# A state-space scan on one Trainium2 core: inputs from diagonals on TensorE, C rows by broadcast DMA, and a four-tile sum over the states

## The chip, the cores and the metric

One core of a Trainium2 chip runs a chain of four layers on 8 sequences of 256 tokens with 128 features. The metric is the device time of the whole program in microseconds. The engines work side by side and meet through semaphores: TensorE (matrix products into PSUM; PE for its products and PEld for its weight loads in the profile), VectorE (DVE), ScalarE (ACT), GpSimd (POOL, which reads and writes SBUF only here) and SyncE (SP, which issues transfers).

## The reference

Layers 0, 1 and 3 are attention layers with a conditioned output and are the same in both kernels. Layer 2 is a Mamba block, and the change lies in it:

```python
dA = jnp.exp(dt_t[:, :, None] * A)
h = h * dA + (dt_t * u_t)[:, :, None] * B_t[:, None, :]
y = jnp.einsum('bdn,bn->bd', h, C_t)
```

This runs over 256 tokens for 8 sequences, 256 channels (two chunks of 128 partitions) and 16 states. B and C are 16 rows each per token, the same for all channels. Afterwards `y = (y + u * D_param) * silu(z)`, an output projection, and `x = x + gate * y`.

## The kernel before

All data are held with the channel or feature on the partition. The stage ahead of the scan (`mamba_tensor`, `mamba_scalar`, `mamba_vector`, `mamba_gpsimd`) works on two halves of 1024 tokens and makes `u`, `zs` = silu(z), `dt` and `dtu` = dt * u. It also makes B and C: TensorE projects them (L659, with weights `xbc3` that repeat the 32 rows at partitions 0, 64 and 96), ScalarE writes their leading bf16 part (`leading_parts`), and VectorE writes two further bf16 parts (`below_leading` L791, `other_parts` L796 and L798), so that a bf16 product with the 0/1 matrix `sel` can restore them in fp32 accuracy.

The scan (`mamba_scan`) has 64 steps: 4 quarters of the tokens (two sequences each) times 16 states. A step covers both channel chunks, a tile of 128x1024. In step t:

- TensorE spreads one row of B over the partitions into `Pbb` (L894) and one row of C into `Pcb` (L900), 512 columns each.
- VectorE multiplies `dtu` by `Pbb` into `bu` (L985); in every fourth step ScalarE copies `Pbb` to SBUF (L962) and GpSimd makes the product instead (L1035).
- ScalarE writes the decay `dA` = exp(dt * A) into PSUM in two activations of 512 columns (L953), and copies `Pcb` to `cs` (L966).
- VectorE runs the recurrence (`tensor_tensor_scan`, L996) from `dA` and `bu` into `hst`.
- GpSimd multiplies `hst` by `cs` into `hc` (L1045); the last step's product is VectorE's (L1024).
- TensorE adds `hc` into `Py` by a product with the identity, 512 columns per chunk in fp32 (L905), two steps late.

After a quarter, VectorE multiplies `Py` by silu(z) (L1001), TensorE projects (L919), VectorE adds into `xT` (L1007), and TensorE opens the next sum with `u * D_param` (L913). The order of each engine's instructions is written out by hand; every wait is for a semaphore count. `bu`, `hst`, `hc` and `cs` are rings of four, `dA` a ring of two. An fp32 product leaves two records on TensorE and two weight loads.

Of the kernel before, what the change touches and what calls it, by code (L numbers as in the profile page):

```python
# [13 lines left out]
CH = DI // 128  # L14
HEADS = (8, 16, 16)
# [22 lines left out]
def cond_seq_kernel(nc, a_x, a_cond, a_w0, a_w1, a_w2, a_dtp, a_cols, a_rows, a_keep0, a_mask1, a_keep3,  # L38
# [5 lines left out]
    with ctx:  # L44
# [71 lines left out]
        bc = sb("bc", [128, N], bf16, keep2)  # L116
        sel = sb("sel", [128, 2 * NS, 128], bf16, keep2)
# [22 lines left out]
        def pair(n, shape, dt_=f32):  # L140
# [9 lines left out]
                 "bc1", "r1", "bc2", "bc3", "dtr", "dtrc", "dtp", "clamp", "eab", "lab", "fresh",  # L150
                 "sel0", "sel1", "sel", "pad", "skipw", "acoef", "ea", "xbc")
        s_mamba = {n: sem(f"m_{n}", front) for n in mamba_steps}
        s_dt, s_dtu = sem("m_dt", front), sem("m_dtu", front)
        xbc3 = sb("xbc3", [D, CH * 128], f32, front)
        sel0, sel1 = sb("sel0", [128, 2 * NS], f32, front), sb("sel1", [128, 2 * NS], f32, front)
# [460 lines left out]
        def mamba_tensor(pe):  # L616
# [31 lines left out]
            def from_u(h, c):  # L648
# [3 lines left out]
                for k in range(0, NH, BANK):  # L652
                    for c2 in range(CH):
# [4 lines left out]
                        else:  # L658
                            last = pe.matmul(Pb[h][:, k:k + BANK], xbc3[:, c2 * 128:(c2 + 1) * 128], uk,  # L659
# [3 lines left out]
            def dt_projection(h, c):  # L663
                if c == 0:
                    pe.wait_ge(s["dtrc"], h + 1)
                else:
                    pe.wait_ge(s["r1"], h + 1)
                wide(P[h][c], dtp[:, c * 128:(c + 1) * 128], dtr[h]).then_inc(s["dtp"], 1)

            pe.wait_ge(s["xbc"], 3 * CH)  # L670
# [13 lines left out]
        def mamba_scalar(act):  # L684
# [37 lines left out]
            def leading_parts(h):  # L722

                act.wait_ge(s["bcp"], h + 1)
                act.activation(bc[:, toks(h)], Pb[h][:, :], ACT.Copy).then_inc(s["bc1"], 1)
# [19 lines left out]
            leading_parts(0)  # L745
# [10 lines left out]
            leading_parts(1)  # L756
# [3 lines left out]
        def mamba_vector(dve):  # L760
# [3 lines left out]
            dve.tensor_tensor(sel0[:, :], ident[:, 0:2 * NS], ident[:, 64:64 + 2 * NS], ALU.add).then_inc(s["sel0"], 1)  # L764
            dve.wait_ge(s["sel0"], 1)
            dve.tensor_tensor(sel1[:, :], sel0[:, :], ident[:, 96:96 + 2 * NS], ALU.add).then_inc(s["sel1"], 1)
# [20 lines left out]
            def below_leading(h):  # L787

                k = h + 1
                dve.wait_ge(s["bc1"], k)  # L790
                dve.tensor_tensor(tmp[h][64:128, :], Pb[h][64:128, :], bc[64:128, toks(h)], ALU.subtract).then_inc(s["r1"], 1)  # L791

            def other_parts(h):
                k = h + 1
                dve.wait_ge(s["r1"], k)
                dve.tensor_copy(bc[64:128, toks(h)], tmp[h][64:128, :]).then_inc(s["bc2"], 1)  # L796
                dve.wait_ge(s["bc2"], k)
# [923 lines left out]
```

## Time and profile before

| | us |
|---|---|
| median of 3 runs | 586.58 (582.36 to 587.15) |
| profiled execution, device time | 592.37 |
| profiled execution, first to last instruction (span) | 590.6 |
| scan stage within the span, 169.9 to 389.4 | 219.5 |
| its end after the last scan instruction | 9.7 |

The profiled execution is 1.0% above the median of the runs. Its span lies 1.8 us under its own device time. Times in the views are us from the start of the span; a group's row gives its total busy time, the mean of one instruction in ns, and the idle time of the engine in front of it with what ended that idle time. A window's row gives the window, its length, the busy us (and count of instructions begun) of PE, PEld, DVE, ACT and POOL, the granted clock as a share of 2.4 GHz, the busy share of the DMA engines, and GB/s. A timeline row gives start, us, engine, line, operation and how many instructions it merges.

### The profile page before, as it was taken

To read this page: it belongs to the slowest core of one execution; us is meant where nothing else is said; L and a number is where in the kernel's file an instruction comes from. 1 tells how busy PE (TensorE), PEld (TensorE's weight loads), DVE (VectorE), ACT (ScalarE), POOL (GpSimd) and SP (SyncE) were. 2 spreads that over 40 slices of the span, in tenths; PEclk is the share of its full clock that TensorE was granted. 3 is DMA by queue.
4 is the path that set the end of the run, shared out by engine and by line. 5 is a ranking of instruction groups with operands and counts; after the bars stand their busy time and mean duration, and the time that the engine had idled before them with its cause. 6 is when DMAs were issued, how large, how long until landed. Compare 5 with 4: busy or idle time off the path is not lost. (4 is left out here: it accounts for less than half of the span.)

```text
span 590.6 us, 6836 instructions
## 1 busy us (share of the span) xinstructions
PE 487.0 (82%) x2227; PEld 229.6 (39%) x2227; DVE 428.2 (73%) x524; ACT 332.6 (56%) x493; POOL 253.9 (43%) x189
## 2 busy tenths in 40 slices
PE   4998999988947777977788788787599999989975
PEld 2585377533312222322233232234145455545531
DVE  2573484374689989899999999947675787878513
ACT  3547654886457655566566666347034555556736
POOL 2321110540129999699889979759000000000000
PEclk9999999899958998899999999999555997989988
DMA  3300000000000000000000000004511122211001
GB/s 111 138 1 2 0 1 0 2 0 0 0 1 1 0 1 0 1 0 1 1 1 0 1 0 2 0 0 133 147 53 52 33 56 52 52 39 56 3 0 72
DMA packets 12223, 14.94 MB, mean 25 GB/s; under 512 B 2481, under 2 KB 9505, under 8 KB 12066
## 3 DMA queue, kind: packets, MB, share of 16 engines
q1 hardware_dynamic: 8442, 11.64, 6.8%
q10 hardware_dynamic: 3752, 2.93, 1.7%
q8 instruction: 16, 0.26, 0.2%
q14 instruction: 13, 0.11, 0.1%
HBM read 9.94 MB, written 4.19 MB: 24 GB/s over the span
## 5 line engine op out<-in xcount | busy, mean ns | idle before, releaser
L1045 POOL TENSOR_TENSOR hc<-hst,cs 128x1024 f32<-128x1024 f32 x63 | 147.2, 2358 | 21.9 <-DVE hst L996 15.4
L996 DVE TENSOR_TENSOR_SCAN hst<-dA,bu 128x1024 f32<-128x1024 f32 x64 | 144.8, 2280 | 2.2 <-ACT dA L953 2.2
L905 PE MATMUL Py<-hc,ident 128*128 128x512 f32 x256 | 124.7, 614 | 10.7 <-POOL hc L1045 10.7
L953 ACT ACTIVATE dA<-dt,acoef 128x512 f32<-128x512 f32 x128 | 83.2, 683 | 42.0 <-DVE hst L996 38.3
L1453 DVE TENSOR_REDUCE mx<-S 128x2 f32<-128x512 f32 x128 | 84.6, 685 | 28.5 <-PE S L1315 27.0
L1434 ACT ACTIVATE E<-S 128x1024 f32<-128x1024 f32 x64 | 65.3, 1024 | 66.8 <-PE S L1383 66.7
L905 PEld LDWEIGHTS Py<-hc,ident 128*128 128x128 f32 x256 | 48.3, 194 | 61.3 <-issue 36.4
L1315 PE MATMUL S<-kst,qst 67*128 67x256 bf16 x256 | 59.1, 321 | 8.5 <-DMA kst<-k_parts 7.0
L985 DVE TENSOR_TENSOR bu<-dtu,Pbb 128x1024 f32<-128x1024 f32 x48 | 57.6, 1201 | 5.9 <-PE Pbb L894 5.9
L1383 PE MATMUL S<-qst,kst 99*128 99x256 bf16 x256 | 54.6, 304 | 6.3 <-DMA qst<-nmT 6.3
L966 ACT ACTIVATE cs<-Pcb 128x512 f32<-128x512 f32 x64 | 37.9, 591 | 37.9 <-PE Pcb L900 27.7
L894 PE MATMUL Pbb<-bc,sel 128*128 128x512 bf16 x64 | 25.6, 400 | 40.4 <-DVE bu L985 32.0
L1298 POOL COPY vs<-vc 128x256 f32 (+1 forms) x8 | 3.2, 402 | 124.8 <-PE PV L1340 124.3
L1340 PE MATMUL PV<-E,vs 128*32 128x256 f32 x512 | 45.7, 440 | 2.2 <-ACT E L1434 2.2
L1035 POOL TENSOR_TENSOR bu<-dtu,bs 128x1024 f32<-128x1024 f32 x16 | 37.8, 2362 | 5.0 <-ACT bs L962 5.0
L894 PEld LDWEIGHTS Pbb<-bc,sel 128*128 128x128 bf16 x64 | 6.3, 98 | 78.7 <-DVE bu L985 64.3
L1315 PEld LDWEIGHTS S<-kst,qst 67*128 67x128 bf16 x256 | 22.4, 108 | 36.7 <-DVE mx L1453 16.6
L1383 PEld LDWEIGHTS S<-qst,kst 99*128 99x128 bf16 x256 | 25.1, 108 | 19.8 <-ACT E L1434 11.7
L900 PE MATMUL Pcb<-bc,sel 128*128 128x512 bf16 x64 | 25.1, 393 | 0.1
L606 POOL TENSOR_TENSOR dtu<-dt,u 128x1024 f32<-128x1024 f32 x4 | 9.4, 2355 | 32.6 <-DVE dt L807 32.6
L599 POOL TENSOR_TENSOR zs<-zs,rq 128x1024 f32<-128x1024 f32 x4 | 7.8, 1951 | 36.0 <-DVE rq L547 35.9
L1340 PEld LDWEIGHTS PV<-E,vs 128*32 128x32 f32 x512 | 11.2, 115 | 18.3 <-issue 10.7
(249 smaller groups left out, 717.0 us busy)
## 6 DMA issues: line engine op xcount, KB each, us to landing
w<-a_w SPq DMA_DIRECT2D x1, 1396.0 KB, 6.0
qst<-q_parts SPq DMA_DIRECT2D x14, 96.0 KB
kst<-k_parts SPq DMA_DIRECT2D x14, 96.0 KB
xT<-a_x SPq DMA_DIRECT2D x2, 512.0 KB, 6.5
out<-xT SPq DMA_DIRECT2D x4, 256.0 KB, 2.0
qst<-q_parts SPq DMA_DIRECT2D x14, 64.0 KB
kst<-k_parts SPq DMA_DIRECT2D x14, 64.0 KB
q_parts<-qpart SPq DMA_DIRECT2D x3, 256.0 KB, 2.3
```

The lines of the kernel that those rows point to most:

```text
L905: last = pe.matmul(Py[:, c * BANK:(c + 1) * BANK], ident[:, :], hc[t % RING][:, c * BANK:(c + 1) * BANK], start=False, stop=True, skip_gro ...
L953: act.activation(dA[t % 2][:, c * BANK:(c + 1) * BANK], dt[c][:, q * BANK:(q + 1) * BANK], ACT.Exp, scale=acoef[:, c * NS + n:c * NS + n + ...
L966: act.activation(cs[t % RING][:, :], Pcb[:, :], ACT.Copy).then_inc(s_ccopy, 1)
L985: dve.tensor_tensor(both(bu[t % RING]), of_quarter(dtu_all, t // NS), over_chunks(Pbb), ALU.mult).then_inc(s_bu, 1)
L996: dve.tensor_tensor_scan(hst[t % RING][:, :], dA[t % 2][:, :], bu[t % RING][:, :], 0.0, ALU.mult, ALU.add).then_inc(s_h, 1)
L1035: pool.tensor_tensor(both(bu[t % RING]), of_quarter(dtu_all, t // NS), over_chunks(bs[k % 2]), ALU.mult).then_inc(s_pbu, 1)
L1045: pool.tensor_tensor(both(hc[t % RING]), both(hst[t % RING]), over_chunks(cs[t % RING]), ALU.mult).then_inc(s_hc, 1)
L1315: last = pe.matmul(S1[h % 2][:, nt, :], qst[p][0:KMAX, h, nt * 128:(nt + 1) * 128], kst[p][0:KMAX, h, :], start=True, stop=True)
L1340: last = pe.matmul(PV[32 * g:32 * g + VW, st % 2, :], vs[p][:, mt, 4 * st + g, :], E[st % 2][:, g, mt, :], start=(mt == 0), stop=(mt == 1))
L1383: last = pe.matmul(S2[j % 2][:, i, mt, :], kst[p][0:KEXP, h, mt * 128:(mt + 1) * 128], qst[p][0:KEXP, h, :], start=True, stop=True)
L1434: act.activation(E[st % 2][:, 2 * (j % 2):2 * (j % 2) + 2, :, :], S2[j % 2][:, :, :, :], ACT.Exp).then_inc(s_e, 1)
L1453: dve.tensor_reduce(mx[:, h, :], S1[h % 2][:, :, :], AX.X, ALU.max).then_inc(s_mx, 1)
```

## The change

The scan keeps 64 steps, but a step is now one sequence, one group of four states and one channel chunk (8 sequences x 4 groups x 2 chunks), again 128x1024 elements.

- **Inputs.** For each sequence, TensorE transposes `dtu` so that tokens lie on the partitions and projects B into the same layout (`prepare`, four transposes of 128x128 and four products with 16 columns); ScalarE copies both out of PSUM (`out_of_psum`, 544 columns); VectorE writes 32 diagonal blocks of 64x64 with the values of B (`diagonals`, 2048 elements in each partition, both operands in SBUF). A step's input is then eight products with 64 rows, 128 output partitions and 128 columns (two states), in two parts of four. In each part the upper and the lower 64 partitions work on different PSUM banks. The recurrence reads this input straight from PSUM, a ring of three tiles that `prepare` uses too; `dA` is now in SBUF, a ring of three, written in four activations of 256 columns.
- **C.** Its rows go to a DRAM tensor (`c_rows`, two small transfers, the second after the second half's projection), and SyncE brings four rows at a time back, broadcast to 128 partitions (`cs`, 512 KB each, one per two steps, a ring of three).
- **Sum.** `hc` of a step is added by eight products of 64x64 with 256 columns. Even states go straight (tiles 0,0 and 1,1 of the array, into `Py`), odd states crosswise (tiles 0,1 and 1,0, into `Pz`). At the end of each sequence ScalarE copies `Pz` out (`odd_out`), and one product with the half-swapping matrix `swapped` adds it to `Py` (`odd_states`, 512 columns).
- **After a sequence** (8 times instead of 4 per quarter, at half the size): silu(z), projection into `Pz`, addition to `xT`, opening of the next sum. GpSimd no longer makes any input; it multiplies all 64 steps. The three-part split of B and C, `xbc3`, `sel` and their copies are gone; `unit` and `swapped` are new small tiles.

The core of the diff:

```diff
-            below_leading(0)
-            other_parts(0)
...
-            below_leading(1)
             clamp(1, 0)
             softplus(0, 1)
             clamp(1, 1)
-            other_parts(1)
...
+                RING, HRING, DRING, BANKS = 4, 5, 3, 3
+                hst, hc, dA, cs = ring("hst", RING, WIDE), ring("hc", HRING, WIDE), ring("dA", DRING, WIDE), ring("cs", CRING, WIDE)
...
+                    if k == 3 and b + 1 < B:
+                        FILLS.append(("prep", b + 1))
+                    FILLS.append(("step", t))
...
+                        src = c_rows[b, g * FOUR_N:(g + 1) * FOUR_N, :].rearrange("n t -> (n t)").unsqueeze(0)
+                        sp.dma_start(cs[k % CRING][:, :], src.to_broadcast([128, WIDE])).then_inc(s_c[k % CRING], 16)
...
+                    def banks_free(what):
+                        f = AT[what]
+                        if f >= BANKS:
+                            kind, i = FILLS[f - BANKS]
+                            if kind == "step":
+                                pe.wait_ge(s_h, i + 1)
+                            else:
+                                pe.wait_ge(s_turned, i + 1)
...
+                    def prepare(b):
+                        to = banks_of(("prep", b))
+                        banks_free(("prep", b))
+                        if b == BH:
+                            pe.wait_ge(s_dtu, CH)
+                        for i in range(TB):
+                            n = slice(b * T + i * 128, b * T + (i + 1) * 128)
+                            for c in range(CH):
+                                pe.transpose(to[:, i * DI + c * 128:i * DI + (c + 1) * 128], dtu[c][:, n], ident[:, :])
+                        for i in range(TB):
+                            n = slice(b * T + i * 128, b * T + (i + 1) * 128)
+                            at = TB * DI + i * NS
+                            for c in range(CH):
+                                last = pe.matmul(to[:, at:at + NS], u[c][:, n], mat("xbc", c, 2 * NS)[:, 0:NS],
+                                                 start=(c == 0), stop=(c == CH - 1), skip_group_check=True)
+                        last.then_inc(s_prep, 1)
...
+                    def inputs(t, part):
+                        b, g, c = of_step(t)
+                        to = banks_of(("step", t))
+                        if part == 0:
+                            banks_free(("step", t))
+                            if t % PER_BATCH == 0:
+                                pe.wait_ge(s_diag, b + 1)
+                        else:
+                            pe.wait_ge(s_half, 2 * (t + 1))
+                        by_state = to[:, :].rearrange("p (n t) -> p n t", t=T)
+                        for i in range(TB):
+                            for r in range(2):
+                                half = (part + r) % 2
+                                rows_ = slice(r * SUB, (r + 1) * SUB)
+                                at = i * 128 + r * SUB
+                                n = slice(g * FOUR_N + 2 * half, g * FOUR_N + 2 * half + 2)
+                                ins = pe.matmul(by_state[:, 2 * half:2 * half + 2, at:at + SUB],
+                                                turned[b % 2][rows_, i * DI + c * 128:i * DI + (c + 1) * 128],
+                                                diag[b % 2][rows_, i, n, :], start=True, stop=True, skip_group_check=True)
+                                if i == TB - 1:
+                                    ins.then_inc(s_half if part == 0 else s_bu, 1)
...
+                        for n in range(FOUR_N):
+                            for r in range(2):
+                                rows_ = slice(r * SUB, (r + 1) * SUB)
+                                o = r if n % 2 == 0 else 1 - r
+                                to = (Py, Pz)[n % 2][o * SUB:(o + 1) * SUB, c * T:(c + 1) * T]
+                                ins = pe.matmul(to, ident[rows_, rows_], hc[t % HRING][rows_, n * T:(n + 1) * T],
+                                                start=(t % PER_BATCH == 0 and n == 1), stop=True, skip_group_check=True)
+                                if n >= 2:
+                                    ins.then_inc(s_y, 1)
...
+                    def odd_states(b):
+                        pe.wait_ge(s_yout, b + 1)
+                        pe.matmul(Py[:, :], swapped[:, :], odd[:, :], start=False, stop=True, skip_group_check=True).then_inc(s_yall, 1)
...
+                        ahead = t + LAG
+                        if ahead < STEPS:
+                            before = AT[("step", ahead)] - 1
+                            if FILLS[before][0] == "prep":
+                                prepare(FILLS[before][1])
+                            inputs(ahead, 0)
+                        if b and k == 2:
+                            odd_states(b - 1)
+                        elif b and k == 3:
+                            output_projection(b - 1)
+                            open_sum(b)
+                        elif b and k == 4:
+                            for late in range(t - 4, t - 1):
+                                add_up(late)
+                        elif t >= LAG:
+                            add_up(t - LAG)
+                        if ahead < STEPS:
+                            inputs(ahead, 1)
...
+                        if t >= DRING:
+                            act.wait_ge(s_h, t - DRING + 1)
...
+                    out_of_psum(0)
                     for t in range(STEPS):
+                        b, k = divmod(t, PER_BATCH)
+                        decay(t)
+                        if k == 2 and b + 1 < B:
+                            out_of_psum(b + 1)
+                        if k == 3 and b:
+                            odd_out(b - 1)
+                    odd_out(B - 1)
...
+                        dve.tensor_tensor(diag[b % 2][:, :, :, :].rearrange("p i n s -> p (i n) s"),
+                                          unit[:, :].unsqueeze(1).to_broadcast([128, TB * NS, SUB]),
+                                          of_b.unsqueeze(2).to_broadcast([128, TB * NS, SUB]), ALU.mult).then_inc(s_diag, 1)
...
+                    diagonals(0)
                     for t in range(STEPS):
+                        b, k = divmod(t, PER_BATCH)
                         scan(t)
+                        if k == 2 and b:
+                            times_silu_z(b - 1)
+                        if k == 4 and b + 1 < B:
+                            diagonals(b + 1)
+                        if k == 3 and b:
+                            into_x(b - 1)
+                    times_silu_z(B - 1)
+                    into_x(B - 1)
...
+                        if t >= HRING:
+                            pool.wait_ge(s_y, TILES4 * (t - HRING + 1))
+                        pool.tensor_tensor(hc[t % HRING][:, :], hst[t % RING][:, :], cs[k % CRING][:, :], ALU.mult).then_inc(s_hc, 1)
...
+                    for h in two:
+                        sp.wait_ge(s_mamba["bc1"], h + 1)
+                        sp.dma_start(c_rows[h * BH:(h + 1) * BH].rearrange("b n t -> n b t"),
+                                     bcrow[NS:2 * NS, toks(h)].rearrange("n (b t) -> n b t", t=T)).then_inc(s_mamba["crow"], 16)
+                    sp.wait_ge(s_mamba["crow"], 16 * HALVES)
```

## Rows read from the trace of the kernel before

**Rows 1.** Profile page: busy time by engine
```profile
PE 487.0 (82%) x2227; PEld 229.6 (39%) x2227; DVE 428.2 (73%) x524; ACT 332.6 (56%) x493; POOL 253.9 (43%) x189
```

**Rows 2.** Windows: scan stage, its regular steps and its start
```profile
169.90:389.40 219.50, 170.91 (x416) 64.56 (x416) 205.66 (x125) 127.04 (x208) 188.48 (x83) 0.96 0.00 1
182.00:228.00 46.00, 34.76 (x83) 12.36 (x83) 43.81 (x27) 27.03 (x46) 45.85 (x22) 0.95 0.00 0
170.00:176.00 6.00, 5.11 (x8) 1.67 (x8) 4.64 (x3) 3.51 (x6) 0.00 (x0) 0.50 0.01 3
```

**Rows 3.** Groups of instructions: busy us, mean ns, idle before it, its releaser
```profile
L1045 POOL TENSOR_TENSOR hc<-hst,cs 128x1024 f32<-128x1024 f32 x63 | 147.2, 2358 | 21.9 <-DVE hst L996 15.4 <-issue 5.2 <-PE Py L905 1.3
L996 DVE TENSOR_TENSOR_SCAN hst<-dA,bu 128x1024 f32<-128x1024 f32 x64 | 144.8, 2280 | 2.2 <-ACT dA L953 2.2
L905 PE MATMUL Py<-hc,ident 128*128 128x512 f32 x256 | 124.7, 614 | 10.7 <-POOL hc L1045 10.7
L953 ACT ACTIVATE dA<-dt,acoef 128x512 f32<-128x512 f32 x128 | 83.2, 683 | 42.0 <-DVE hst L996 38.3 <-PEq L1593 3.6
...
L985 DVE TENSOR_TENSOR bu<-dtu,Pbb 128x1024 f32<-128x1024 f32 x48 | 57.6, 1201 | 5.9 <-PE Pbb L894 5.9
...
L962 ACT ACTIVATE bs<-Pbb 128x512 f32<-128x512 f32 x16 | 9.5, 596 | 3.4 <-PE Pbb L894 2.9
...
L1007 DVE SCALAR_TENSOR_TENSOR xT<-Py,gate,xT 128x256 f32<-128x256 f32 x8 | 3.4, 470 | 2.1 <-PE Py L919 2.1
...
L1216 DVE TENSOR_TENSOR az<-aPa,arstd 128x512 f32<-128x512 f32 x4 | 2.8, 692 | 4.8 <-ACT arstd L1195 4.8
```

**Rows 4.** Timeline of TensorE around one set of four column tiles in the softmax
```profile
500.52 0.38 PE L1383 MATMUL S<-qst,kst 99*128 99x256 bf16 x2
500.83 0.64 PE L1340 MATMUL PV<-E,vs 128*32 128x256 f32 x8
501.41 0.39 PE L1315 MATMUL S<-kst,qst 67*128 67x256 bf16 x2
500.83 0.16 PEld L1340 LDWEIGHTS PV<-E,vs 128*32 128x32 f32 x8 [0.21 <-ACT E L1434]
```

**Rows 5.** TensorE timeline and groups: full-array fp32 products
```profile
38.85 1.91 PE L424 MATMUL Pb<-ident,zs 128*128 128x128 f32 x16
...
212.24 1.98 PE L905 MATMUL Py<-hc,ident 128*128 128x512 f32 x4 [2.19 <-POOL hc L1045]
...
L202 PE MATMUL Pb<-semb,w 128*128 128x8 f32 x36 | 4.6, 255 | 0.0
```

**Rows 6.** Timeline of ScalarE: 256-column activations with a scale column
```profile
56.43 4.04 ACT L507 ACTIVATE dt<-z,film_t,film_s 128x256 f32<-128x256 f32 x8
```

**Rows 7.** Timeline of the end of the scan: GpSimd, then VectorE
```profile
376.75 4.65 POOL L1045 TENSOR_TENSOR hc<-hst,cs 128x1024 f32<-128x1024 f32 x2
...
379.70 2.78 DVE L1024 TENSOR_TENSOR hc<-hst,cs 128x1024 f32<-128x1024 f32 x1
...
388.49 0.88 DVE L1007 SCALAR_TENSOR_TENSOR xT<-Py,gate,xT 128x256 f32<-128x256 f32 x2 [2.08 <-PE Py L919]
```

**Rows 8.** Timeline of VectorE over the last projections and the first scan
```profile
159.12 1.23 DVE L791 TENSOR_TENSOR tmp<-Pb,bc 64x1024 f32<-64x1024 f32 x1 [1.76 <-ACT bc L725]
...
164.07 1.76 DVE L796 CAST bc<-tmp 64x1024 bf16<-64x1024 f32 x1
165.87 1.22 DVE L798 TENSOR_TENSOR bc<-tmp,bc 32x1024 bf16<-32x1024 f32 x1
...
168.33 1.28 DVE L807 SCALAR_TENSOR_TENSOR dt<-Pb,cols,dt 128x1024 f32<-128x1024 f32 x1
...
173.61 2.28 DVE L996 TENSOR_TENSOR_SCAN hst<-dA,bu 128x1024 f32<-128x1024 f32 x1
```

**Rows 9.** Issues of transfers: KB each and median us to landing
```profile
xT<-a_x SPq DMA_DIRECT2D x2, 512.0 KB, 6.5
...
w<-a_w SPq DMA_DIRECT2D x1, 512.0 KB, 3.5
```

More of the change, by code:

```diff
@@ L866, in mamba_scan @@
-                Py = ps("Py", [128, WIDE], f32, on)
-                def both(tile):
-                    return tile[:, :].rearrange("p (c t) -> p c t", c=CH)
-                def over_chunks(tile):
-                    return tile[:, :].unsqueeze(1).to_broadcast([128, CH, BANK])
-                def of_quarter(tile, q):
-                    return tile[:, :, q * BANK:(q + 1) * BANK]
-                def on_pool(t):
-                    return t % 4 == 3
-                def inputs(t, pool):
-                    return sum(on_pool(k) == pool for k in range(t + 1))
@@ L885, in mamba_scan @@
-                block = on.enter_context(nc.Block())
+                RING, HRING, DRING, BANKS = 4, 5, 3, 3
+                hst, hc, dA, cs = ring("hst", RING, WIDE), ring("hc", HRING, WIDE), ring("dA", DRING, WIDE), ring("cs", CRING, WIDE)
+                turned = ring("turned", 2, TB * (DI + NS))
+                diag = [sb(f"diag{p}", [128, TB, NS, SUB], f32, on) for p in range(2)]
+                bu = [ps(f"bu{p}", [128, WIDE], f32, on) for p in range(BANKS)]
+                Py, Pz = ps("Py", [128, CH * T], f32, on), ps("Pz", [128, CH * T], f32, on)
@@ new lines, in mamba_scan, with banks_of, _ @@
+                AT = {what: f for f, what in enumerate(FILLS)}
+                def banks_of(what):
+                    return bu[AT[what] % BANKS]
+                block = on.enter_context(nc.Block())
+                @block.sync
+                def _(sp):
+                    for k in range(B * GROUPS_N):
+                        b, g = divmod(k, GROUPS_N)
+                        if k >= CRING:
+                            sp.wait_ge(s_hc, CH * (k - CRING + 1))
+                        src = c_rows[b, g * FOUR_N:(g + 1) * FOUR_N, :].rearrange("n t -> (n t)").unsqueeze(0)
+                        sp.dma_start(cs[k % CRING][:, :], src.to_broadcast([128, WIDE])).then_inc(s_c[k % CRING], 16)
+                    for p in range(CRING):
+                        sp.wait_ge(s_c[p], 16 * len(range(p, B * GROUPS_N, CRING)))
@@ L1011, in _ @@
+                    diagonals(0)
                     for t in range(STEPS):
[L1012 to L1014 removed]
+                        b, k = divmod(t, PER_BATCH)
                         scan(t)
[L1016 to L1020 removed]
```

261 lines of the change are left out of this document (100 added, 161 removed).

## The prediction

> **What bounds the kernel now.** I read the page first, for the busy shares of the whole program; they average four layers and decide nothing [rows 1]. So I cut out the scan with the windows. The stage takes 219.5 us for 64 steps, 3.43 us a step. In its regular steps, 46 us without a change of quarter, VectorE is busy 43.8 us and GpSimd 45.85, TensorE only 34.8 and ScalarE 27.0 [rows 2]. The groups say with what: per step VectorE runs a recurrence of 2.28 us and three quarters of an input product of 1.20, 3.18 in all; GpSimd runs 1.25 products of 2.36, 2.95 in all [rows 3]. Recurrence and input product overlap a little at their edges, so both engines need about 2.95 to 3.1 us a step. The two bound the scan together, and 64 such steps are 190 us; the other 30 us are the start, three changes of quarter and the end. The change must be read against both engines.
>
> **What leaves the stage.** All 48 input products on VectorE (48 x 1.20 = 57.6 us) and all 16 on GpSimd (16 x 2.36 = 37.8) [rows 3]. The floor becomes the recurrence, 64 x 2.28 = 146 us, and the C product, 64 x 2.36 = 151. I take the same 2.28 with the input in PSUM and `dA` in SBUF: before, one operand of the two was in PSUM as well, only the other one.
>
> **What VectorE gets.** Per sequence: silu(z) over 512 columns, 0.69 (the 512-column product of L1216); addition to `xT`, 0.47 (L1007) [rows 3]; and `diagonals`, 2048 elements. From 0.69 for 512 and 1.20 for 1024 an element costs 1.0 ns, so 2.2 us. Sum 8 x 2.28 + 0.69 + 0.47 + 2.2 = 21.6 us a sequence, 173 us for eight.
>
> Both operands of `diagonals` lie in SBUF. At the end of the scan stands the one such instruction of before: L1024 took 2.78 us where a product of its size takes 1.20, and it ended 1.08 us after GpSimd's last product did (379.70 + 2.78 against 376.75 + 4.65) [rows 7]. So the two engines exclude each other there. In the new order GpSimd is idle when `diagonals` issues, since a step and the addition to `xT` give it 2.75 us for its 2.36. VectorE goes first and GpSimd waits 2.2 us, which its slack absorbs: 8 x 2.36 + 2.2 = 21.1 a sequence. If it went the other way, VectorE would wait up to 2.36 us, 17 us over seven sequences; I take 0 and keep 17 for the range.
> The Trainium skill, SBUF — State Buffer, "Who interferes with whom", states this: a VectorE instruction with two SBUF inputs and a GpSimd instruction that reads SBUF block each other fully, the second to issue waiting. By this rule, the trace agrees.
>
> **What TensorE gets** decides the forecast. No row shows products in row tiles, so the prices come from neighbours. An fp32 product leaves two records. Sixteen records of 128 columns take 1.91 us, 0.11 each, and with only 8 columns a record still takes 0.128 of busy time (4.6 / 36), so the weight load sets this floor; a record of 512 columns takes 0.43 (four in 1.98) and one of 256 half, 0.215 [rows 5]. Four fp32 products in four column tiles, eight records of 256 columns, took 0.64 us in all, where one after another they would take 1.72 [rows 4]. Tiles do run side by side.
> - One part of the inputs: eight records in two row tiles. Side by side 4 x 0.11 and the first load, 0.55 us; one after another 0.99. I take 0.55, because the four column tiles, the nearest row, ran fully abreast, loads too (eight in 0.16 us).
> - The sum of a step: sixteen records of 256 columns, four abreast: 4 x 0.215 + 0.05 = 0.92; two abreast 1.8. Before: 1.72.
> - Going from one tile shape to another: the gap ahead of the column tiles is 0.10 us (500.52 + 2 x 0.107 to 500.83), behind them at most 0.15 [rows 4]. Two such changes a step, 0.1 each; bounds 0 and 0.3.
> - Per step 0.55 + 0.92 + 0.55 + 0.2 = 2.2 us, against 34.8 busy us for some 15.5 steps before, 2.25 [rows 2].
> - Per sequence: `prepare`, eight products at 0.22 and a load, 1.9; `odd_states`, projection and opening, 0.97 each; three more changes of shape, 0.3: 5.1 us. Sum 8 x 2.2 + 5.1 = 22.9 us, 183 for eight.
>
> The Trainium skill, TensorEngine Tiling (Array Packing), "Key Properties", speaks against this change: a change of tiling mode drains TensorE. The trace bears it out as the gap above. The page gives no price; by the gap's two ends 16 changes a sequence cost 1.6 to 2.4 us.
>
> **ScalarE**: four activations of 256 columns. Eight with a scale column took 4.04 us, 0.49 apart [rows 6]; from L953's 0.68 for 512 columns one would expect 0.45. So 1.8 to 2.1 a step plus 0.65 twice a sequence for the PSUM copies (L962: 0.60 for 512 columns) [rows 3]: at most 18 us a sequence. It stays hidden; `dA` is three steps deep.
>
> **DMA**: 512 KB each two steps, 5.5 to 6 us. Transfers of that size landed in 3.5 and 6.5 us (the latter with a second one in flight) [rows 9], and the ring issues each four steps ahead. I take 0. SyncE has nothing behind its waits for GpSimd. In the stage ahead the two small transfers of C end while VectorE still works.
>
> **The new wait.** At each sequence change k = 2, VectorE's `times_silu_z` stands behind the recurrence of that step and in front of the next. It needs `odd_states`, and on TensorE that is queued behind the first part of the inputs two steps ahead, which needs the bank that this very recurrence reads. So after the recurrence ends: hand-over 0.15, part 0.55, change 0.1, `odd_states` 0.97, its tail into PSUM 0.17, hand-over 0.15: 2.1 us of idle VectorE, and some 0.4 more because TensorE comes late from `prepare` and the sums. I take 2.5. `prepare` itself fits, as it needs the previous recurrence only.
> Hence per sequence VectorE 21.6 + 2.5 = 24.1 us against TensorE's 22.9: they nearly balance, and VectorE's line with its wait sets the pace.
>
> **The sum of the stage.** First recurrence: `prepare` at the half clock that the start shows (0.50, [rows 2]) 3.8, copy 0.65, `diagonals` 2.2, three parts at the half clock 3.3, hand-overs 0.6: 10.5 us after the start, where it was 3.7 (173.61 - 169.9) [rows 8]. Recurrences 145.9. Seven `diagonals` 15.4. Seven times 0.69 + 0.47 = 8.1. Seven waits 17.5. End: C product 2.5, sum 1.25, copy 0.8, `odd_states` 1.4, silu(z) 0.85, projection 1.3, addition 0.6: 8.7. Together 206 us, against 219.5: 13.5 us less.
> Ahead of the stage VectorE loses L791, L796 and L798 of the second half, 1.23 + 1.76 + 1.22 = 4.2 us between 159.1 and 169.6 [rows 8]. ScalarE's exp and log for the last chunk then come last: its clamp at 162.3 to 163.6, exp and log 2.2, last VectorE step 1.3, so 167.1 in place of 169.6. I take 2.5; bounds 0 and 4.2.
> 592.4 - 13.5 - 2.5 = 576.4 us for the profiled execution, 1.0% above the median of the runs as before; for the median 586.6 - 16 = 570.6, rounded to 571.
>
> **The rivals.**
> 1. Row tiles do not run side by side (or their weight loads take turns). Then each part costs 0.99, a step 0.88 more, TensorE 22.9 + 7.0 = 29.9 us a sequence, which it alone sets: 8 x 29.9 + start and end 14 = 253 us, 34 more than before; with the 2.5 ahead, 618 us, slower. TensorE sets the pace as soon as a part takes over 0.65 us, and the change loses from 0.75 on. For it: no row shows row tiles, and the load floor is already the cost. Against it: the eight column-tile loads within 0.16 us [rows 4]. 0.13.
> 2. TensorE is the bound by a little: changes of shape at 0.2 to 0.3, parts at 0.65. Then 22.9 + 16 x 0.1 + 16 x 0.1 = 26.1 us a sequence, about 2 over my 24.1: 16 us more, 587, no change. For it: TensorE has only 1.2 us of slack a sequence. 0.12.
> 3. The sum is only two abreast: 8 x 0.9 more, 30 us a sequence: 618. [rows 4] speak against it; with rival 1 as well the scan would be some 55 us longer still. 0.04.
> The Trainium skill, TensorE: Matmul & The Clock Gate, "The mechanism", says a weight load overlaps running products only where the row groups differ; tiles of the same rows would then take turns, as in this rival. The four column tiles share all rows and did not.
> 4. The broadcast takes over 6 us a transfer: at 7, 32 x 7 + 10 = 234, 599 us. 0.03.
> 5. TensorE falls to the half clock while in small tiles; every term of its 22.9 doubles: above 700 us. It is busier than before, where it held 0.95 [rows 2]. 0.02.
> The change would not do what it says only as in rivals 1 and 3.
>
> **How the numbers follow.** My forecast has 0.66: 571, and with the unknown terms at their ends 561 (4.2 ahead, waits of 1.5, a start of 8) to 584 (parts 0.6, hand-overs 0.2, a blocked VectorE now and then). Rival 2 adds 581 to 594. Range 560 to 594, which holds 0.78. A measurement of this kernel can tell about 1%, 6 us; the three runs spread 0.8%. Faster by over 1%: my forecast and the cheap edge of rival 2, 0.69. Within 1%: 0.11. Slower: rivals 1, 3, 4, 5, 0.20.
>
> **What would show it.** Right: VectorE about 90% busy in the scan with one gap of 2 to 3 us a sequence, ahead of `times_silu_z`; first recurrence some 10 us after the stage's start; TensorE's records of `inputs` in pairs that start together; `bu` never awaited in regular steps. Wrong: VectorE waiting for `inputs` in each step (rivals 1 and 2), pairs that start 0.11 us apart (rival 1), GpSimd waiting for transfers (rival 4), `diagonals` well over 2.2 us (the port).

## The result, and the profile after

The changed kernel took 560.24 us (median of 4 runs, 554.39 to 568.32) against 586.87 for the kernel before on the same chip (582.36 to 591.05): ratio 0.951, interval 0.940 to 0.963. The forecast was 571, range 560 to 594; at 0.951 of the 586.6 from which it started the change gives 558, faster than the range. The profiled execution took 560.11 us, its span 558.4. The same kernel on a second chip gave 565.45 (median of 6 runs, 555.99 to 569.03) against 590.17, 0.958, so that 560 to 565 is what it takes. Both kernels have slower executions now and then, and all ratios with an interval leave those out, so that they need not be the quotient of the two medians beside them.

The page after, and the windows of the stage, of one sequence with its change, and of the start (from, to and length, then busy us and instructions of TensorE, its weight loads, VectorE, ScalarE and GpSimd, then granted clock, DMA share, GB/s); they answer to [rows 1, 2]:

```profile
PE 489.5 (88%) x4035; PEld 289.8 (52%) x4035; DVE 381.6 (68%) x482; ACT 321.4 (58%) x557; POOL 227.7 (41%) x166
```
```profile
166.70:363.60 196.90, 180.66 (x2224) 128.22 (x2224) 166.85 (x88) 115.81 (x272) 167.50 (x68) 0.95 0.26 87
...
238.50:261.10 22.60, 21.71 (x284) 15.52 (x280) 20.74 (x12) 14.53 (x34) 20.57 (x9) 1.00 0.26 94
166.70:172.70 6.00, 2.92 (x14) 2.85 (x16) 2.29 (x1) 3.32 (x9) 0.00 (x0) 0.50 0.81 257
```

The stage is 196.9 us long, where it was 219.5. In one sequence TensorE is busy 21.7 us of 22.6, VectorE 20.7, GpSimd 20.6. Busy shares alone would name TensorE as the bound; the next views and the experiments say otherwise.

Groups of instructions after, with the idle time ahead of them; they answer to [rows 3]:

```profile
L1100 POOL TENSOR_TENSOR hc<-hst,cs 128x1024 f32<-128x1024 f32 x64 | 160.6, 2542 | 24.8 <-DVE hst L1062 24.0
L1062 DVE TENSOR_TENSOR_SCAN hst<-dA,bu 128x1024 f32<-128x1024 f32 x64 | 141.9, 2267 | 5.9 <-PE bu L935 4.6
...
L935 PE MATMUL bu<-diag,turned 64*128 64x128 f32 x1024 | 82.0, 297 | 9.8 <-DVE hst L1062 6.6
...
L963 PE MATMUL Py<-hc,ident 64*64 64x256 f32 x512 | 66.7, 389 | 4.2 <-POOL hc L1100 4.2
L963 PE MATMUL Pz<-hc,ident 64*64 64x256 f32 x512 | 66.7, 389 | 0.0
...
cs<-c_rows SPq DMA_DIRECT2D x32, 512.0 KB, 3.6
```

VectorE waited for the inputs (`bu`) 4.6 us in the whole stage, 3.1 of them at its start. TensorE waits for VectorE instead. The inputs: 1024 records in 82.0 us of busy time, 0.64 for a part of eight; in turn they would take 0.11 each, 0.9 a part. The sum: 1024 records of 256 columns in 66.7 us, 1.04 a step.

Now a sequence change on VectorE, from the timeline after (start, length, engine, line, and in brackets the idle time ahead with its releaser):

```profile
249.29 2.26 DVE L1062 TENSOR_TENSOR_SCAN hst<-dA,bu 128x1024 f32<-128x1024 f32 x1
253.42 0.69 DVE L1070 TENSOR_TENSOR u<-Py,zs 128x512 f32<-128x512 f32 x1 [1.86 <-PE Py L970]
254.03 2.28 DVE L1062 TENSOR_TENSOR_SCAN hst<-dA,bu 128x1024 f32<-128x1024 f32 x1
256.22 0.46 DVE L1076 SCALAR_TENSOR_TENSOR xT<-Pz,gate,xT 128x256 f32<-128x256 f32 x1
...
258.79 2.27 DVE L1053 TENSOR_TENSOR diag<-unit,turned 128x2048 f32<-128x2048 f32 x1
260.97 13.17 DVE L1062 TENSOR_TENSOR_SCAN hst<-dA,bu 128x1024 f32<-128x1024 f32 x6
276.00 0.69 DVE L1070 TENSOR_TENSOR u<-Py,zs 128x512 f32<-128x512 f32 x1 [1.86 <-PE Py L970]
```

One sequence is 276.00 - 253.42 = 22.58 us, and VectorE has a single gap in it, ahead of silu(z), as forecast. The six recurrences take 13.17 us in all, not 6 x 2.28 = 13.7: they start 2.178 apart. Each instruction on VectorE starts 0.09 to 0.10 us before the record of the one ahead ends (254.03 + 2.28 = 256.31, next at 256.22). Summed by starts: 8 x 2.178 + 0.61 + 0.38 + 2.2 + a gap of 1.95 = 22.6.

TensorE at the same place; of the sum's sixteen records, which four tiles share, the first and last two for `Py` stand here:

```profile
249.43 0.71 PE L935 MATMUL bu<-diag,turned 64*128 64x128 f32 x8 [0.58 <-DVE hst L1062]
250.08 0.43 PE L963 MATMUL Py<-hc,ident 64*64 64x256 f32 x2
...
250.77 0.38 PE L963 MATMUL Py<-hc,ident 64*64 64x256 f32 x2
...
251.10 1.23 PE L935 MATMUL bu<-diag,turned 64*128 64x128 f32 x16
252.25 1.12 PE L970 MATMUL Py<-odd,swapped 128*128 128x512 f32 x2
```

A sum and the change of shape behind it take 251.10 - 250.08 = 1.02 us, the first part of the inputs and the change behind it 0.65, and both parts in one go 1.1 to 1.15: 2.1 to 2.2 a step. `odd_states` follows the part that had to wait for the recurrence ending at 251.55, and ends at 253.37; VectorE's silu(z) starts 0.05 later.

### The profile page after: what moved, and what is told of

Its sections match the earlier page's. It is cut to its first block and busy times, and to the rows that moved or that the text cites. A ratio compares the mean times of both kernels' runs of the same rounds, so it can differ in the third digit from the quotient of the medians.

```text
span 558.4 us, 10388 instructions
## 1 busy us (share of the span) xinstructions
PE 489.5 (88%) x4035; PEld 289.8 (52%) x4035; DVE 381.6 (68%) x482; ACT 321.4 (58%) x557; POOL 227.7 (41%) x166
## 5 line engine op out<-in xcount | busy, mean ns | idle before, releaser
L1100 POOL TENSOR_TENSOR hc<-hst,cs 128x1024 f32<-128x1024 f32 x64 | 160.6, 2542 | 24.8 <-DVE hst L1062 24.0
L1020 ACT ACTIVATE dA<-dt,acoef 128x256 f32<-128x256 f32 x256 | 107.7, 497 | 40.7 <-DVE hst L1062 40.7
L935 PE MATMUL bu<-diag,turned 64*128 64x128 f32 x1024 | 82.0, 297 | 9.8 <-DVE hst L1062 6.6
L935 PEld LDWEIGHTS bu<-diag,turned 64*128 64x128 f32 x1024 | 66.9, 193 | 38.6 <-issue 26.4
L963 PE MATMUL Py<-hc,ident 64*64 64x256 f32 x512 | 66.7, 389 | 4.2 <-POOL hc L1100 4.2
L963 PE MATMUL Pz<-hc,ident 64*64 64x256 f32 x512 | 66.7, 389 | 0.0
L963 PEld LDWEIGHTS Py<-hc,ident 64*64 64x64 f32 x512 | 31.7, 133 | 21.2 <-POOL hc L1100 5.7
L963 PEld LDWEIGHTS Pz<-hc,ident 64*64 64x64 f32 x512 | 31.7, 133 | 0.0
L1053 DVE TENSOR_TENSOR diag<-unit,turned 128x2048 f32<-128x2048 f32 x8 | 18.7, 2340 | 3.6 <-ACT turned L1028 3.6
L1028 ACT ACTIVATE turned<-bu 128x544 f32<-128x544 f32 x8 | 5.0, 623 | 26.7 <-PE bu L913 26.7
```

What stands on the lines that cost most here:

```text
L935: ins = pe.matmul(by_state[:, 2 * half:2 * half + 2, at:at + SUB], turned[b % 2][rows_, i * DI + c * 128:i * DI + (c + 1) * 128], diag[b % ...
L963: ins = pe.matmul(to, ident[rows_, rows_], hc[t % HRING][rows_, n * T:(n + 1) * T], start=(t % PER_BATCH == 0 and n == 1), stop=True, skip ...
L1020: act.activation(dA[t % DRING][:, n * T:(n + 1) * T], dt[c][:, toks_of(b)], ACT.Exp, scale=acoef[:, at:at + 1]).then_inc(s_dA, 1)
L1053: dve.tensor_tensor(diag[b % 2][:, :, :, :].rearrange("p i n s -> p (i n) s"), unit[:, :].unsqueeze(1).to_broadcast([128, TB * NS, SUB]), ...
L1100: pool.tensor_tensor(hc[t % HRING][:, :], hst[t % RING][:, :], cs[k % CRING][:, :], ALU.mult).then_inc(s_hc, 1)
```

## The experiments

Two theories stood at first. **Theory 1**: VectorE's line sets the pace, with its one wait for `odd_states`. **Theory 2**: TensorE sets it, 95% busy, and that wait only passes its lateness on. "Period" is one sequence in the steady part, "stage" the scan from its first instruction to the last addition to `xT`, both of the profiled execution. Where two times stand side by side ("568.72 against 589.91"), the second is the median of the kernel before on the same chip. Where only one execution was made, its time says little, and the period and the stage carry the reading.

**1. silu(z) a step later.** silu(z), the addition to `xT`, the projection and the late sums each move one step down.

```
-  if k == 2 and b: times_silu_z(b - 1)
-  if k == 4 and b + 1 < B: diagonals(b + 1)
-  if k == 3 and b: into_x(b - 1)
+  if k == 3 and b: times_silu_z(b - 1)
+  if k == 4 and b: into_x(b - 1)
+  if k == 4 and b + 1 < B: diagonals(b + 1)
```
TensorE: `output_projection` and `open_sum` at k == 4 instead of 3, the late `add_up` at 5 instead of 4.

> The product with silu(z), the addition to x, the projection and the opening all come one step later, so that VectorE no longer stands still behind the third recurrence of a sequence; TensorE does the same work. In the changed kernel a sequence takes 22.6 us. Theory 1, VectorE with its wait of 1.86 us sets the pace: 20.7 us a sequence, scan stage 13 us shorter. Theory 2, TensorE (own work about 22.3 to 22.5 us a sequence) is the bound as well: 22.3 to 22.6 us, stage shorter by 0 to 2 us, and the wait turns up in front of other recurrences.

Measured: 568.72 against 589.91, ratio 0.965 (0.954 to 0.977); period 23.18, stage 199.8. Neither theory. The gap is gone, and something else came. VectorE, then GpSimd:

```profile
232.88 2.28 DVE L1064 TENSOR_TENSOR_SCAN hst<-dA,bu 128x1024 f32<-128x1024 f32 x1
235.07 0.46 DVE L1078 SCALAR_TENSOR_TENSOR xT<-Pz,gate,xT 128x256 f32<-128x256 f32 x1
235.45 4.34 DVE L1055 TENSOR_TENSOR diag<-unit,turned 128x2048 f32<-128x2048 f32 x1
...
235.29 2.36 POOL L1102 TENSOR_TENSOR hc<-hst,cs 128x1024 f32<-128x1024 f32 x1
```

`diagonals` now starts at 235.45, 0.29 us behind the recurrence's end (232.88 + 2.28 = 235.16), since the addition to `xT` got in between, and GpSimd's product of that very recurrence starts at 235.29, 0.16 earlier. `diagonals` then takes 4.34 us in place of 2.27 and ends 2.14 after GpSimd does: it did nothing while GpSimd worked. The 2.07 us lost are more than the 1.95 won, and a wait of 0.39 ahead of the fourth recurrence comes on top.

**2. Half of the sum.** Of the four states of a step only the first two are added up; the output lacks half of the states.

```
-  for n in range(FOUR_N):
+  for n in range(2):
```

> Leaves out the addition of two of each four states (the output lacks them): TensorE has 0.43 us less in each step, 3.4 us a sequence, all other engines and all waits stay. Theory 1, VectorE with its wait: 22.3 to 22.6 us a sequence, as in the changed kernel. Theory 2, TensorE alone is the bound and VectorE's wait only its lateness: about 20.7 us.

Measured: 567.62 (one execution), stage 198.4, period 22.58. The gap ahead of silu(z) stays:

```profile
252.95 0.69 DVE L1069 TENSOR_TENSOR u<-Py,zs 128x512 f32<-128x512 f32 x1 [1.86 <-PE Py L969]
```
```profile
251.14 0.72 PE L935 MATMUL bu<-diag,turned 64*128 64x128 f32 x8 [0.23 <-DVE hst L1061]
251.79 1.13 PE L969 MATMUL Py<-odd,swapped 128*128 128x512 f32 x2
```

TensorE now stands idle 0.23 us before the recurrence frees its bank, and the gap is 1.86 us as before: it is the hand-over chain (recurrence, part, `odd_states`, silu(z)), with nothing of TensorE's lateness in it. Theory 1 holds for the changed kernel. (The granted clock was 0.85 in a part of this run, with two longer sequences, 24.07 and 23.66; the rows shown are from a stretch at 1.00.)

**3. Both together** (edits 1 and 2; the output lacks half of the states).

> Both edits together (the output lacks half of the states). Theory 1: 20.7 us a sequence, as with the later silu(z) alone. Theory 2, both bound: only both edits together reach 20.7 us; the later silu(z) alone stays above 22.

Measured: 563.99 (one execution), stage 199.1, periods 21.7 to 24.5: the blocked `diagonals`, 4.29 us, hide what it was to show, and the granted clock fell to 0.50 within the longest sequence (270.7 to 274.0). Inconclusive.

**4. The sum on the full array.** Four full-array products with the identity straight into `Py`, no exchange of halves.

```
-  for r in range(2): ... to = (Py, Pz)[n % 2][o * SUB:(o + 1) * SUB, ...]
-      pe.matmul(to, ident[rows_, rows_], hc[...][rows_, ...])
+  pe.matmul(Py[:, c * T:(c + 1) * T], ident[:, :], hc[t % HRING][:, n * T:(n + 1) * T])
```
`odd_states` and its copy fall away.

> Undoes the four tiles: each step is added by four products with the full identity, 256 columns each, all straight into Py, without the crosswise states, their copy and their product. TensorE gets 0.86 us more in each step and 1.1 less a sequence. Tiles worth what the records say: TensorE at about 28 us a sequence, stage near 240 us, the whole near 603 us, slower than the kernel before. Rival, TensorE has slack enough that the tiles matter little: 24 us a sequence, stage near 208.

Measured: 592.65 against 589.91, ratio 1.007 (0.995 to 1.019); stage 227.6, period 27.4. TensorE's timeline, and the window of a sequence:

```profile
257.98 1.16 PE L935 MATMUL bu<-diag,turned 64*128 64x128 f32 x16
259.07 1.99 PE L959 MATMUL Py<-hc,ident 128*128 128x256 f32 x8
260.99 0.72 PE L935 MATMUL bu<-diag,turned 64*128 64x128 f32 x8
```
```profile
216.00:239.00 23.00, 23.00 (x174) 18.79 (x174) 17.48 (x9) 10.10 (x24) 18.62 (x8) 1.00 0.26 91
```

The sum takes 260.99 - 259.07 = 1.92 us in place of 1.02, and recurrences start 3.016 us apart, TensorE's 1.92 + 1.09. Its window is full. Here TensorE is the bound, and this is what rivals 1 to 3 would have looked like. The stage is 12 us shorter than the 240 expected: the period came out at 27.4 in place of 28, and the last sequences are shorter (25.8 and 21.5). The four tiles are worth 30.7 us of the stage; without them the change gains nothing.

**5. The order of the row tiles.** All products of one row tile, then all of the other: `for r in range(2): for i in range(TB)` in place of the reverse.

> The changed kernel with the four products of each input part in another order: both products of the lower row tile first, then both of the upper. If each row tile has its own queue, the order does not matter: a part stays at 0.55 us, a sequence at 22.6 us. If TensorE starts products strictly in order, only the middle two overlap: a part takes 0.75 to 1.0 us, TensorE 25.5 to 30 us a sequence and sets the pace.

Measured: 562.69 (one execution), period 22.63, stage 198.9. The groups of the inputs:

```profile
L935 PE MATMUL bu<-diag,turned 64*128 64x128 f32 x1024 | 86.1, 300 | 6.7 <-DVE hst L1062 3.4
```

0.67 us a part against 0.64. The single records still start in pairs, 13 ns apart (7 ns in the changed kernel, the next pair 112 ns on). The tiles run side by side however they are interleaved in the program. The Trainium skill, TensorE: Matmul & The Clock Gate, "The mechanism", would let a weight load overlap only where the row groups differ. Loads of the sum's four tiles, two of them on the same rows, start within 20 ns in the changed kernel, and the next four loads begin 0.05 us later (250.13 behind 250.08), while the four products of the first set, 0.43 us each, still run; by this rule the trace disagrees.

**6. The kernel before with the leading parts of B and C alone** (the second and third bfloat16 part are left out, so its output differs): it takes away what the change removes ahead of the stage and nothing else (one wait of TensorE's that these instructions released is for ScalarE's copy instead).

```
-  below_leading(0); other_parts(0)
...
-  below_leading(1)
-  other_parts(1)
```

> The kernel before without the second and third bf16 parts of B and C (four VectorE instructions for each half go; their partitions hold the leading part, so the output differs). My sum gives 2.5 us less ahead of the scan (start at about 167.4 in place of 169.9), nothing else. Rival: it is hidden behind ScalarE's exponentials, 0 to 1 us.

Measured: 585.42 against 590.17, ratio 1.002 (0.997 to 1.007). ScalarE ahead of the stage:

```profile
159.06 1.01 ACT L725 ACTIVATE bc<-Pb 128x1024 bf16<-128x1024 f32 x1
...
168.28 1.30 ACT L949 ACTIVATE dA<-dt,acoef 128x512 f32<-128x512 f32 x2 [1.61 <-PEq L1589]
```

From the copy of B and C to the stage 9.2 us; before 11.8 (158.08 to 169.90), in the changed kernel 9.1. The 2.6 us are there, and too small for the whole time to show.

**7. `diagonals` first.** Edit 1, with `diagonals` ahead of `into_x` at k == 4.

> As the kernel with the later silu(z), but at the fifth step of a sequence VectorE makes the diagonals ahead of the addition to x, so that it issues them in the moment in which the recurrence ends, when GpSimd stands idle. Theory 3, the two-SBUF-operand product and GpSimd's product exclude each other and the one that issues first goes first: diagonals 2.3 us again in place of 4.34, GpSimd's product behind it 4.3 us, a sequence 21.1 us in place of 23.2, stage about 186 us. Rival, the 4.34 us come from something else in the later order (a late operand): they stay, a sequence 23 us.

Measured: 563.31 against 590.17, ratio 0.964 (0.957 to 0.972); period 22.29, stage 196.5. VectorE, then GpSimd:

```profile
253.04 2.29 DVE L1064 TENSOR_TENSOR_SCAN hst<-dA,bu 128x1024 f32<-128x1024 f32 x1 [1.23 <-ACT dA L1022]
...
258.01 2.27 DVE L1055 TENSOR_TENSOR diag<-unit,turned 128x2048 f32<-128x2048 f32 x1
...
258.23 4.26 POOL L1102 TENSOR_TENSOR hc<-hst,cs 128x1024 f32<-128x1024 f32 x1 [0.41 <-issue]
```

The swap of two lines turns the lock around: `diagonals` 2.27, GpSimd 4.26 in place of 2.36. The Trainium skill, SBUF — State Buffer, "Who interferes with whom", says that the later issuer waits and that issue order decides; by this rule the two traces agree, 4.34 against 2.27 us. But a new wait stands ahead of the fourth recurrence, 1.23 us, put down to ScalarE, so that the period is 22.29 and not the 21.1 expected, and the stage 196.5, not 186.

**8, 9. ScalarE's copy later; and the inputs ahead of the late sums.** Edit 7, plus

```
-  if k == 2 and b + 1 < B: out_of_psum(b + 1)
+  if k == 3 and b + 1 < B: out_of_psum(b + 1)
```
alone (the first text), and with the second part of the inputs ahead of the late `add_up` at k == 5 as well (the second).

> The same with ScalarE's copy moved alone. The decay's 1.2 us go; the 0.2 us ahead of the eighth recurrence, where TensorE stands behind the addition to x, stay: 21.1 to 21.5 us a sequence.

> As the kernel with the diagonals first, and two waits more taken away: ScalarE copies the transposed inputs out of PSUM behind the decay of the fourth step instead of ahead of it (that decay was late by 1.2 us in each sequence), and TensorE makes the second input part of the sixth step ahead of the four late additions. Theory: VectorE then never waits in a sequence, 8 x 2.18 + 0.58 + 0.39 + 2.2 = 20.6 us; GpSimd needs 8 x 2.34 + 2.2 = 20.9, so 20.9 to 21.2 us a sequence in place of 22.3, stage about 187 us, the whole 8 to 10 us below the changed kernel. Rival: TensorE's own work of 22.3 us a sequence now sets the pace and it stays at 22.3.

Measured, copy alone: 562.47 (one execution), period 22.29, stage 196.4; nothing gained. The row reads

```profile
252.28 2.29 DVE L1064 TENSOR_TENSOR_SCAN hst<-dA,bu 128x1024 f32<-128x1024 f32 x1 [1.23 <-issue]
```

The gap is as long, only the label of ScalarE is gone: two releasers came at the same time, and the label named one. The other was the second part of the inputs: TensorE starts the run of input products that ends in it 0.85 us ahead of this recurrence in experiment 7 (252.19, then 253.04) and 0.84 us ahead of it here (251.44, then 252.28). With both edits: 558.38 against 590.38, ratio 0.947 (0.943 to 0.952), period 21.85, stage 191.8, and

```profile
252.05 2.29 DVE L1065 TENSOR_TENSOR_SCAN hst<-dA,bu 128x1024 f32<-128x1024 f32 x1 [1.12 <-issue]
```

VectorE still waits ahead of the fourth recurrence, so neither the 20.9 to 21.2 us of the theory nor the 22.3 of the rival came. This is the best version: its stage is 5.0 to 5.9 us shorter than that of the changed kernel's two profiled executions. About 1.4 us of that is not the edits' but the clock's, which was 1.00 at the end of this stage and 0.50 at the end of those (see "Start and end" below); a steady sequence gains 0.74. Whole times say 558.4 against 560.2 and 565.5, from three chips, with intervals that overlap; it is the stage that shows the gain.

**10. The same with the second part of the inputs ahead of the sum at k == 1 too.**

> As the kernel with both waits taken away, and in the second step of each sequence, behind the eight products that prepare the next one, TensorE makes the second part of the inputs ahead of the addition of a finished step. Theory: the 1.1 us that VectorE still waits ahead of the fourth recurrence are these inputs coming late, not the decay (moving ScalarE's copy alone left them). Then they go: 20.8 to 21.2 us a sequence in place of 21.85, stage about 186 us. Rival: TensorE is full over the whole sequence, and the wait turns up elsewhere, at 21.85 us.

Measured: 565.10 against 588.12, ratio 0.955 (0.947 to 0.963); period 22.11, stage 195.3.

```profile
252.40 2.29 DVE L1068 TENSOR_TENSOR_SCAN hst<-dA,bu 128x1024 f32<-128x1024 f32 x1 [0.43 <-issue]
255.25 0.69 DVE L1076 TENSOR_TENSOR u<-Py,zs 128x512 f32<-128x512 f32 x1 [0.57 <-PE Py L970]
```

The wait ahead of the fourth recurrence falls from 1.12 to 0.43, one of 0.57 ahead of silu(z) takes its place, and some 0.1 appear between others: what TensorE does earlier for one it does later for the next. The wait for the inputs was named rightly, but the period, 22.11, is longer than that of the best version.

**11. The best version with half of the sum** (the output lacks half of the states).

> The kernel with both waits taken away, and the addition of two of each four states left out (the output lacks them): 3.4 us less for TensorE in a sequence, nothing else. If TensorE's own work is what holds that kernel at 21.85 us a sequence, it falls to VectorE's 20.6 to 20.9. If a chain of waits holds it, it stays at 21.5 to 21.9.

Measured: 561.24 (one execution), stage 189.6, periods 20.68 to 22.41.

```profile
296.44 0.67 DVE L1072 TENSOR_TENSOR u<-Py,zs 128x512 f32<-128x512 f32 x1
...
299.22 2.71 DVE L1055 TENSOR_TENSOR diag<-unit,turned 128x2048 f32<-128x2048 f32 x1
...
302.25 15.40 DVE L1064 TENSOR_TENSOR_SCAN hst<-dA,bu 128x1024 f32<-128x1024 f32 x7
317.57 0.67 DVE L1072 TENSOR_TENSOR u<-Py,zs 128x512 f32<-128x512 f32 x1
```

In the last three sequences VectorE has no gap at all, so the 1.12 us was TensorE's: it is a second bound close above VectorE's line. What is left is GpSimd's: its products follow each other without a pause here, and `diagonals` comes upon one that is still running, 2.71 us (3.99 in an earlier sequence). Where it doesn't, a sequence takes 20.7 us, VectorE's line alone. In the three sequences before them there were still two waits, 0.43 and 1.03 us. The second (272.5 to 273.6) falls into a stretch in which the granted clock was 0.50 (270.9 to 274.3) and the two parts of the inputs took 2.08 us in place of 1.16; the first was for the inputs, at a clock of 1.00, and why these were late isn't settled.

**12. Only the first three broadcasts of C** (later steps use old rows of C, so the output differs).

```
-  for k in range(B * GROUPS_N):
+  for k in range(CRING):
```

> The changed kernel with only the first three of its 32 broadcast transfers of C (the later steps use old rows, so the output differs). Theory, the transfers are hidden (3.6 us each, one in 5.6 us, issued four steps ahead): 22.6 us a sequence and a stage of 197 us as before. Rival, their writes slow GpSimd or VectorE: the stage gets 2 us or more shorter.

Measured: three runs of 554.36 to 567.04 against 590.38; ratio 0.946 (0.937 to 0.955). One more execution took 1138.23 us and is left out. Period 22.59, stage 195.6, and the window of a sequence, with a DMA share of 0.01 in place of 0.29, has the busy times of the changed kernel:

```profile
216.00:239.00 23.00, 22.11 (x288) 15.69 (x282) 21.14 (x12) 14.95 (x36) 20.98 (x9) 1.00 0.01 2
```

29 transfers of 512 KB less change nothing: they are hidden. The stage is 1.2 and 2.1 us shorter than in the changed kernel's two profiles; 1.4 us of it are the clock at its end, as the next section shows.

## Why the prediction was right in direction and wrong in size

The profiled execution was forecast at 576.4 and took 560.1, 16.3 us less. Ahead of the stage 3.2 us went (2.5 forecast; experiment 6 measures 2.6). Behind the stage, where nothing changed, this execution was 6.4 us shorter than that of before (194.8 against 201.2). Over the profiles of this case that same code took 194.7 to 208.1 us; such a difference is no effect of the change, but goes with the granted clock. The windows behind the stage, of before, of after, and of experiment 10, the longest:

```profile
389.40:590.60 201.20, 171.82 (x1228) 84.64 (x1228) 129.68 (x271) 104.99 (x129) 24.87 (x20) 0.84 0.20 55
363.60:558.40 194.80, 164.75 (x1228) 82.94 (x1228) 129.23 (x271) 105.08 (x129) 24.84 (x20) 0.87 0.21 57
363.60:571.70 208.10, 176.39 (x1228) 87.26 (x1228) 129.89 (x272) 104.99 (x129) 24.85 (x20) 0.81 0.20 53
```

TensorE does the same 1228 instructions in 171.8, 164.8 and 176.4 us at a mean clock of 0.84, 0.87 and 0.81, and VectorE, ScalarE and GpSimd are busy equally long each time, within 0.7 us. So these 6.4 us of the miss are chance and not the change. The other 9.3 us are in the stage, 196.8 in place of 206.1.

**What VectorE gets: the step that failed.** The prediction summed eight recurrences at their duration, 8 x 2.28, though it had said that VectorE's instructions overlap at their edges. Back to back they start 2.178 apart. That is 64 x 0.1 = 6.4 us in the stage. Most of it could be read in the trace of before, where a pair of recurrences took 4.47 us, not 4.56, and so started 2.19 apart; the rest is the record itself, 2.267 on average in place of 2.280. The small additions, 0.61 and 0.38 by starts in place of 0.69 and 0.47, are 1.2 more. Experiments 1, 7 and 8 have the same 2.178 wherever nothing is awaited.

**The new wait.** Its place, its cause and its chain were right (experiment 2). The size was 1.95 by starts (1.86 by the row) in place of 2.5: the 0.4 us for a late TensorE did not exist, and the chain takes 1.86, not 2.1. Waits in the stage came to 16.5 us (what is left of it when the other terms are taken off) in place of 17.5, since the first and the last sequences had others in their place: three waits of 2.75 us in all ahead of recurrences in the first two, 2.86 at the first change, none at the last, and two `diagonals` of 2.56 and 2.54 us.

**Start and end.** TensorE, ScalarE and VectorE at the start, then VectorE at the end, after:

```profile
166.74 1.09 PE L908 MATMUL bu<-ident,dtu 128*128 128x128 f32 x4 [5.91 <-PEq L1648]
...
169.38 0.62 ACT L1028 ACTIVATE turned<-bu 128x544 f32<-128x544 f32 x1 [4.29 <-PE bu L913]
...
170.04 2.29 DVE L1053 TENSOR_TENSOR diag<-unit,turned 128x2048 f32<-128x2048 f32 x1 [3.63 <-ACT turned L1028]
175.46 6.65 DVE L1062 TENSOR_TENSOR_SCAN hst<-dA,bu 128x1024 f32<-128x1024 f32 x3 [3.13 <-PE bu L935]
...
360.20 0.69 DVE L1070 TENSOR_TENSOR u<-Py,zs 128x512 f32<-128x512 f32 x1 [6.43 <-PE Py L970]
363.06 0.48 DVE L1076 SCALAR_TENSOR_TENSOR xT<-Pz,gate,xT 128x256 f32<-128x256 f32 x1 [2.17 <-PE Pz L975]
```

First recurrence 8.75 us after the start in place of 10.5: `prepare` and its hand-over took 2.65, not 3.8, though the clock was 0.50 as assumed, and the rest 6.1 in place of 6.75. The end took 9.8 in place of 8.7: 6.43 us of waiting for the last sum and `odd_states` (5.95 by the terms) and 2.86 from silu(z) to the addition (2.15). That excess is the clock, which fell to 0.50 at 359.2, before the last `odd_states` had ended; the terms had taken the full clock. In experiment 12 it stayed at 1.00, and the same two waits were

```profile
361.00 0.69 DVE L1070 TENSOR_TENSOR u<-Py,zs 128x512 f32<-128x512 f32 x1 [5.99 <-PE Py L970]
362.91 0.48 DVE L1076 SCALAR_TENSOR_TENSOR xT<-Pz,gate,xT 128x256 f32<-128x256 f32 x1 [1.22 <-PE Pz L975]
```

which is 1.4 us less and an end of 8.4. Start, recurrences, small additions, waits, end: -1.75 - 6.4 - 1.2 - 1.0 + 1.1 = -9.3.

**What TensorE gets.** Right. A step takes 2.1 to 2.2 us (2.2); a part 0.64 (0.55), the sum with a change of shape 1.02 (0.92 + 0.1). Row tiles do run side by side, and the drain at a change of tiling mode, which the Trainium skill states in TensorEngine Tiling (Array Packing), "Key Properties", costs about 0.1 us here: the inputs start 0.33 us behind the last set of the sum, where sets of it follow each other at 0.216. Rivals 1 to 3 fell. Experiments 4, 9 and 11 show how near they were: a TensorE with 0.9 us more a step sets the pace at 27.4 us a sequence, and with VectorE's gap removed, TensorE's lateness fills 1.1 us of it.

**GpSimd, ScalarE, DMA.** Right. Six of GpSimd's products took 4.25 to 4.40 us behind `diagonals` (2.27), the rest 2.35; the slack took it in. Experiment 1 shows the other order, forecast at up to 2.36 us, to cost 2.07. The transfers are hidden (experiment 12).

**The range** was made from terms that were each taken at their duration; their common error of 4% on VectorE's line was in no bound. Its cheap end is also added up wrong: 1.7 ahead, 7.0 for the waits and 2.5 at the start, taken from 571, give 559.8 and not 561. By the stage and the time ahead of it alone the change is worth 22.7 + 3.2 = 25.9 us, 10 more than forecast, and the median would be 560.7, at the edge of the range; the ratio puts it at 558.

## What to carry to other kernels

Price an engine that runs back to back by the distance of the starts, not by the durations of the records: 0.1 us a recurrence was 6.4 us of the stage here. Before calling a difference in unchanged code scatter, compare the granted clock and TensorE's busy time of the two stretches. Before moving an instruction to remove a wait, look at what it will meet at its new place: one 0.46 us addition ahead of `diagonals` made GpSimd issue first and cost 2.07 us a sequence, more than the wait had. Where three engines lie within 2 us of each other in a period of 22, taking one wait away buys 0.3 to 0.7 us, not the 1.95 that it measures; and a releaser's label tells who came last, not who else was late.

## What the runs showed of the hardware

- fp32 products in two row tiles (64 rows, 128 columns of weights and of data): the two of a pair start 7 ns apart, the next pair 112 ns on; in the program's other order 13 ns apart.
- Four tiles of 64 x 64, fp32, 256 columns: all four start within 20 ns, the next four 0.216 us on.
- A product on VectorE with both operands in SBUF and one on GpSimd exclude each other whole: 2.27 or 4.34 us for the one, 4.26 or 2.36 for the other, by who issued first, with 0.16 us (GpSimd first) or 0.22 us (VectorE first) between the issues.
- Code that did not change took 194.7 to 208.1 us behind the stage from one profiled execution to another, with a mean granted clock from 0.87 to 0.81, TensorE's busy time from 164.1 to 176.4 us and that of the other engines unchanged. That is more than most of the effects that these experiments looked for; only stage and period tell them apart.
- With a granted clock of 0.50 in place of 1.00 at the end of the stage, the last `odd_states` and projection kept VectorE waiting 1.4 us longer (6.43 and 2.17 in place of 5.99 and 1.22).
